# One layer of scan attention and FFN: how the first quarters of x are loaded, normalized and ordered

## The chip, the cores and the metric

The program runs on the 8 NeuronCores of one Trainium2 chip. Each core computes one of 8 sequences (2048 rows of 1024 float32) with its own copy of the weights; the cores exchange nothing. The metric is the device time of the slowest core, in microseconds.

## The reference

```python
def attn(x):                        # x: (T, D) = (2048, 1024) per core, after a LayerNorm
    xn = rms_norm(x)
    M = (xn @ W_m.T).reshape(T, 256, 2, 2)
    M = M / maximum(sqrt(sum(M**2, (-2, -1))), 1e-6)
    S = running products S[t] = M[t] @ M[t-1] @ ... @ M[0]
    h = (S @ v).reshape(T, 512)
    return x + out_scale * (h @ W_proj.T)
x = x + attn(layernorm(x))
y = x + tanh(layernorm(x) @ weight @ aux_weight1 @ aux_weight2 + bias)
```

## The kernel before, in words

The 2048 rows are cut into four quarters (`q`) of four tiles of 128 rows (`jt`). Row `512 q + 256 jj + 2 p + par` lies in partition `p`; the tile's number joins `par` and `jj`. All work is written out by hand: one program per engine, in a fixed order, with semaphores between them. What stands later in an engine's program waits for what stands before it, whether it needs it or not.

For each quarter: x is loaded (`load_first`, lines 218 and 329). VectorE takes mean and variance of each row (`stats_in`; for quarter 3 ScalarE does, `stats_act`, four operations a tile, and VectorE's `stats_in(3, 0, 4)` only waits for all four and prepares two numbers a row). ScalarE makes reciprocal roots (`rstd`), VectorE the products `-mean * rstd` (`stats_out`), and `apply1` writes the normalized tile in bfloat16, on ScalarE, or on VectorE for two tiles of quarter 0. TensorE turns each tile by eight multiplications with the identity (`turn`), ScalarE copies the turned tile out of PSUM (`turned_out`), and TensorE multiplies it with `w_scan` in four jobs of 16 matmuls (`scan_in(q, h, ep)`). ScalarE copies each result and its square out (`m_out`); VectorE adds the squares (`norm_add`, `norm_sum`), ScalarE takes the reciprocal root (`inverse`), VectorE multiplies (`norm_mul`) and then runs the scan over 512 times as a tree: `up_mul`, `up_add` by levels, then `down_mul`, `down_add`, and `leaf_mul`, `leaf_add`. ScalarE's `cast` puts half of the states into bfloat16. The projection (`proj`), the residual, a second LayerNorm on ScalarE and POOL, and the FFN follow.

The three FFN weights are multiplied into one on the chip: `fold1` (eight jobs of TensorE, evicted by `fold1_out`) and `fold2`. These jobs stand between the scan's on TensorE. PSUM has four buffers of two banks; a table (`pe_order`) gives each job the next of them in turn, and a job waits until the one four places before it has been read out.

Loads go on two queues. SP loads quarter 0, later `w_proj`, x a second time, the turns by DMA, and the stores. POOL waits for the first landed piece of quarter 0 and then issues quarter 1, `w_scan` (four pieces of 1 MB, cast from float32 to bfloat16 as they move), the FFN weights, and quarters 2 and 3 when the slots of quarters 0 and 1 are free. The bias is loaded to three partitions and split into three bfloat16 parts by five operations of VectorE (`split_bias`).

Of the kernel before, what the change touches and what calls it, by code (L numbers as in the profile page):

```python
# [1338 lines left out]
```

## Time and profile before

| | us |
|---|---|
| median of the runs shown (257.89 to 259.11) | 258.5 |
| the profiled execution's own time | 258.02 |
| its span on core 0, the slowest | 256.4 |
| spans of the other cores | 252.6 to 256.2 |
| TensorE (PE) busy on core 0 | 216.7 (85%) |
| VectorE (DVE) busy | 200.1 (78%) |
| ScalarE (ACT) busy | 173.5 (68%) |
| GpSimd (POOL) busy | 34.4 (13%) |

The span runs from the first to the last instruction of a core; the device time has 1.6 us around it. A busy share is an average over stages: here the first third of the span, in which x and the weights come in, and the rest, in which TensorE works almost without a pause, have different limits. A row of a timeline gives the start in us from the span's start, the length, the engine, the line of the kernel, the operation, what it writes and reads with shapes, and in brackets how long the engine was idle before it and what ended that. Operations of one engine overlap by about 0.1 us, so the distance from one start to the next is what an operation costs.

### The profile page before, as it was taken

How to read it: one execution, taken by the hardware profiler on the slowest of the kernel's cores; microseconds unless marked ns; L12 is line 12 of the kernel's file. 1: busy time of each engine (PE TensorE's matmuls, PEld its weight loads, DVE VectorE, ACT ScalarE, POOL GpSimd, SP SyncE). 2: the span in 40 equal slices, each digit the busy share in tenths (PEclk: the TensorE clock that was granted, in tenths of full speed). 3: DMA queues.
4: the chain of work that ended last, by engine and by line, in shares of the span. 5: the costliest groups of instructions: out<-in, count | busy, mean ns of one | idle time of the engine just before them, and what ended most of it. 6: DMA issues, size and time to landing. Idle time of an engine off the chain costs nothing.

```text
span 256.4 us, 3632 instructions; the slowest of 8 cores (252.6 to 256.4 us)
## 1 busy us (share of the span) xinstructions
PE 216.7 (85%) x1056; PEld 100.4 (39%) x1056; DVE 200.1 (78%) x331; ACT 173.5 (68%) x250; POOL 34.4 (13%) x61
## 2 busy tenths in 40 slices
PE   0023779599999399999999999999999999999883
PEld 0022234244444144454444444444444444444331
DVE  0389707789997899968999998898999889872143
ACT  1165379834679998999956688769568673457831
POOL 2452000200100000000000042133432110011100
PEclk9999999889999769999999999999999999999998
DMA  4999999999984119708838067243985745434364
GB/s 73 249 190 201 155 174 173 169 305 247 279 153 79 24 42 306 146 2 296 135 64 327 3 196 215 41 46 51 346 219 151 218 124 162 148 143 82 118 212 164
DMA packets 30634, 41.19 MB, mean 161 GB/s; under 512 B 22419, under 2 KB 22419, under 8 KB 30230
## 3 DMA queue, kind: packets, MB, share of 16 engines
q1 hardware_dynamic: 26144, 24.13, 33.8%
q0 software_dynamic: 4176, 16.78, 30.7%
q8 instruction: 9, 0.15, 0.2%
q14 instruction: 11, 0.09, 0.1%
q10 hardware_dynamic: 294, 0.05, 0.1%
HBM read 35.70 MB, written 8.39 MB: 172 GB/s over the span
## 4 chain that ended last, share of the span: by engine, by line
PE 68%; DMA 14%; ACT 9%; issue 4%; POOL 2%; DVE 1%; ACTq 0%; DVEq 0%; SPq 0%; POOLq 0%
PE ps L413 20%; PE ps L476 18%; PE ps L441 11%; DMA ws<-w_scan 10%; PE ps L456 9%; PE ps L427 8%; DMA xs<-x 3%; PE ps L471 2%; PE ps L399 2%; ACT xn L597 1%; ACT xn L595 1%; DMA xnT<-w 1%; ACT w L659 1%; ACT xn L585 1%; POOL xs L332 1%
## 5 line engine op out<-in xcount | busy, mean ns | idle before, releaser
L413 PE MATMUL ps<-xnT,ws 128*128 128x512 bf16 x256 | 60.3, 392 | 9.2 <-DMA ws<-w_scan 6.1
L476 PE MATMUL ps<-w,xnT 128*128 128x512 bf16 x256 | 57.9, 379 | 2.1 <-DMA xnT<-w 2.1
L413 PEld LDWEIGHTS ps<-xnT,ws 128*128 128x128 bf16 x256 | 25.2, 100 | 40.9 <-issue 14.0
L476 PEld LDWEIGHTS ps<-w,xnT 128*128 128x128 bf16 x256 | 24.9, 98 | 32.8 <-issue 3.1
L399 PE MATMUL ps<-ident_sb,xn 128*128 128x128 bf16 x128 | 11.4, 246 | 24.0 <-ACT xn L585 21.9
L427 PE MATMUL ps<-w,w 128*128 128x512 bf16 x128 | 31.3, 403 | 0.0
L456 PE MATMUL ps<-wpb,hT 128*128 128x512 bf16 x128 | 29.9, 379 | 0.0
L441 PE MATMUL ps<-w,w 128*128 128x512 bf16 x128 | 28.8, 379 | 0.0
L617 ACT ACTIVATE ab<-ps 128x1024 f32<-128x1024 f32 x16 | 16.3, 1021 | 13.8 <-PE ps L413 13.8
L689 ACT ACTIVATE bt<-ps 128x1024 f32<-128x1024 f32 x15 | 15.1, 1011 | 10.8 <-PE ps L476 10.8
L351 POOL TENSOR_SCALAR ve<-ss 128x1 f32<-128x1 f32 x16 | 7.0, 436 | 113.0 <-ACT xn L659 69.6
L917 DVE SCALAR_TENSOR_TENSOR ab<-sq,ab 128x2048 f32<-128x2048 f32 x8 | 18.3, 2288 | 3.5 <-ACT sq L628 3.5
L399 PEld LDWEIGHTS ps<-ident_sb,xn 128*128 128x128 bf16 x128 | 9.5, 110 | 27.5 <-issue 25.6
L427 PEld LDWEIGHTS ps<-w,w 128*128 128x128 bf16 x128 | 13.0, 103 | 16.2 <-issue 3.3
L456 PEld LDWEIGHTS ps<-wpb,hT 128*128 128x128 bf16 x128 | 12.5, 98 | 15.1
L441 PEld LDWEIGHTS ps<-w,w 128*128 128x128 bf16 x128 | 12.5, 98 | 14.9
L605 ACT ACTIVATE xnT<-ps 128x1024 bf16<-128x1024 bf16 x16 | 16.2, 1021 | 2.0 <-PE ps L399 2.0
L585 ACT ACTIVATE xn<-xs,bxn,lnr 128x1024 bf16<-128x1024 f32 x14 | 17.2, 1235 | 0.5 <-DVE bxn L885 0.5
L942 DVE TENSOR_TENSOR tmp<-ab 128x1024 f32<-128x1024 f32 (+7 forms) x30 | 17.3, 577 | 0.0
L904 DVE TENSOR_TENSOR sq<-sq 128x1024 f32<-128x1024 f32 x8 | 9.8, 1223 | 8.5 <-ACT sq L621 8.5
L621 ACT ACTIVATE sq<-ps 128x1024 f32<-128x1024 f32 x16 | 16.3, 1021 | 0.0
L867 DVE BATCH_NORM_STATS2 bn<-xs 128x6 f32<-128x512 f32 x12 | 8.2, 687 | 9.6 <-DMA xs<-x 9.6
(88 smaller groups left out, 307.8 us busy)
## 6 DMA issues: line engine op xcount, KB each, us to landing
w<-w_ffn POOLq DMA_DIRECT2D x8, 512.0 KB, 9.5
xs<-x POOLq DMA_DIRECT2D x2, 2048.0 KB, 30.7
xs<-x SPq DMA_DIRECT2D x2, 2048.0 KB, 9.0
y<-xs SPq DMA_DIRECT2D x8, 512.0 KB, 3.5
xs<-x SPq DMA_DIRECT2D x4, 512.0 KB, 10.2
xs<-x POOLq DMA_DIRECT2D x4, 512.0 KB, 10.2
ws<-w_scan POOLq DMA_DIRECT2D x4, 512.0 KB, 20.9
w<-w_ffn1t POOLq DMA_DIRECT2D x2, 1024.0 KB, 34.1
```

The source lines that it names most:

```text
L399: mm = e.transpose(out[:, 128 * g:128 * (g + 1)], xn1[:, jt, 128 * g:128 * (g + 1)], ident[:, :])
L413: mm = e.matmul(pair("m", q, h, ep)[:, 512 * e2:512 * (e2 + 1)], ws[:, job, e2, g, :], xnT[:, q % 2, g, :], start=(g == 0), stop=(g == 7))
L427: mm = e.matmul(pair("f1", eb)[:, 512 * c:512 * (c + 1)], w2[:, eb, k, :], w1[:, k, 512 * c:512 * (c + 1)], start=(k == 0), stop=(k == 7))
L441: mm = e.matmul(pair("f2", cb)[:, 512 * f:512 * (f + 1)], w12[:, k, 128 * cb:128 * (cb + 1)], w3[:, k, 512 * f:512 * (f + 1)], start=(k == ...
L456: mm = e.matmul(pair("p", q, jt)[:, 512 * c:512 * (c + 1)], hT[:, q % 2, kt, jt // 2, 128 * (jt % 2):128 * (jt % 2 + 1)], wpb[:, kt, 512 * ...
L476: mm = e.matmul(pair("f", q, jt)[:, 512 * c:512 * (c + 1)], xnT[:, q % 2, g, 128 * jt:128 * (jt + 1)], w123[:, g, 512 * c:512 * (c + 1)], ...
L585: e.activation(xn1[:, jt, :], xs[:, SLOT1[q], jt, :], AF.Identity, bias=bxn[:, n:n + 1], scale=lnr[:, 1, n:n + 1]).then_inc(xn_ready if q ...
L605: out = e.activation(xnT[:, q % 2, :, 128 * jt:128 * (jt + 1)], src[:, 1024 * (jt % 2):1024 * (jt % 2 + 1)].rearrange("p (g c) -> p g c", ...
L617: e.activation(ab[:, q % 2, 2 * ep:2 * ep + 2, :, h, :], src[:, :].rearrange("p (e a u) -> p e a u", e=2, a=2), AF.Copy)
L621: e.activation(sq[:, h, 2 * ep:2 * ep + 2, :], src[:, :].rearrange("p (e t) -> p e t", e=2), AF.Square).then_inc(sem_free("m", q, h, ep), 1)
L917: e.scalar_tensor_tensor(m, inv.unsqueeze(1).broadcast_to([128, 4, 2, 256]), 1e6, m, OP.min, OP.mult).then_inc(normed, 1)
L942: return step(e.tensor_tensor(t, late[:, :, 1, :].unsqueeze(2).broadcast_to(shape), early[:, 1, :, :].unsqueeze(1).broadcast_to(shape), OP ...
```

## The change

Rows of x are read and stored in another grouping: a partition's two neighbouring rows (`par` 0 and 1) now make one row of 8 KB, and tile `jt` is `2 jj + par`, no longer `2 par + jj`; `column` puts the turned tiles back into the old order for the scan. Quarter 0 comes in two DMAs of 1 MB, quarter 1 in two. On POOL, two pieces of `w_scan` go ahead of quarter 1, and then halves of quarter 1 and pieces of `w_scan` alternate; quarter 3 goes behind all of `w_ffn2`. The products `-mean * rstd` of quarter 0 are made by ScalarE (`shift0`) from a negated mean. VectorE normalizes three of the four tiles of quarter 1, and the bias is split in one piece behind quarter 0. Semaphores count quarters 0 and 1 tile by tile, so `xn_ready` counts from quarter 2 on. TensorE's, ScalarE's and VectorE's orders are new up to the statistics of quarter 3.

```diff
-    x_v = x_d.rearrange("(q jj p par) d -> q p par jj d", q=4, jj=2, p=128, par=2)
+    x_v = x_d.rearrange("(q jj p par) d -> q p jj (par d)", q=4, jj=2, p=128, par=2)
...
+        def column(jt):
+
+            return 128 * (2 * (jt % 2) + jt // 2)
...
-            def load_first(q, jt):
-                e.dma_start(out=xs[:, SLOT1[q], jt, :],
-                            in_=x_v[q, :, jt // 2, jt % 2, :]).then_inc(x_in[q][jt], 16)
+            def load_first(q, jj):
+                e.dma_start(out=piece(xs[:, SLOT1[q]])[:, jj, :],
+                            in_=x_v[q, :, jj, :]).then_inc(x_in[q][2 * jj], 16)
...
-                    e.wait_ge(xn_ready, 12)
+                    e.wait_ge(xn_ready, 8)
...
-                e.wait_ge(xn_ready, 8)
+                e.wait_ge(xn_ready, 4)
                 e.dma_start(out=scalec[:, :], in_=sc_d).then_inc(scale_in, 16)
                 e.dma_start(out=wpn, in_=wp_d).then_inc(wpx_in, 16)
...
-            for jt in range(4):
-                load_first(0, jt)
+            load_first(0, 0)
+            load_first(0, 1)
...
             e.wait_ge(x_in[0][0], 16)
-            for jt in (0, 1, 2):
-                load_first(1, jt)
             load_ws(0)
-            load_first(1, 3)
-            for i in (1, 3, 2):
-                load_ws(i)
+            load_ws(1)
+            load_first(1, 0)
+            load_ws(2)
+            load_first(1, 1)
+            load_ws(3)
             load_w1(0)
             load_w1(1)
             load_w2(0)
             load_first(2)
-            load_w2(1)
+            for i in (1, 2, 3):
+                load_w2(i)
             load_first(3)
-            load_w2(3)
             load_w3(0)
-            load_w2(2)
...
             scan_in(0, 1, 0)
-            scan_in(0, 1, 1)
             turn(1, 2)
             turn(1, 3)
+            scan_in(0, 1, 1)
             scan_in(1, 0, 0)
             scan_in(1, 0, 1)
+            scan_in(1, 1, 0)
             fold1(0)
-            scan_in(1, 1, 0)
+            scan_in(1, 1, 1)
             fold1(1)
-            scan_in(1, 1, 1)
...
+            def shift0(jt):
+
+                e.wait_ge(lnr_ready, jt + 1)
+                e.activation(bxn[:, jt:jt + 1], negm[:, jt:jt + 1], AF.Copy,
+                             scale=lnr[:, 1, jt:jt + 1]).then_inc(ln_ready, 1)
...
-                    xnT[:, q % 2, :, 128 * jt:128 * (jt + 1)],
+                    xnT[:, q % 2, :, column(jt):column(jt) + 128],
...
+            m_out(0, 0, 0)
             rstd(1, 0, 2)
-            apply1(1, 0)
-            m_out(0, 0, 0)
-            apply1(1, 1)
             m_out(0, 0, 1)
             turned_out(1, 0)
+            turned_out(1, 1)
             rstd(1, 2, 4)
-            turned_out(1, 1)
+            apply1(1, 2)
             inverse(0, 0)
-            apply1(1, 2)
             m_out(0, 1, 0)
-            apply1(1, 3)
-            m_out(0, 1, 1)
             turned_out(1, 2)
             turned_out(1, 3)
+            m_out(0, 1, 1)
+            m_out(1, 0, 0)
             inverse(0, 1)
-            m_out(1, 0, 0)
             m_out(1, 0, 1)
+            m_out(1, 1, 0)
+            inverse(1, 0)
             fold1_out(0)
-            inverse(1, 0)
-            m_out(1, 1, 0)
+            rstd(2, 0, 4)
+            apply1(2, 0)
+            m_out(1, 1, 1)
             fold1_out(1)
-            rstd(2, 0, 4)
-            m_out(1, 1, 1)
-            stats_act(3, 0)
             inverse(1, 1)
-            apply1(2, 0)
-            stats_act(3, 1)
-            turned_out(2, 0)
-            stats_act(3, 2)
             apply1(2, 1)
             fold1_out(2)
             apply1(2, 2)
+            turned_out(2, 0)
             fold1_out(3)
+            apply1(2, 3)
             turned_out(2, 1)
-            apply1(2, 3)
+            stats_act(3, 0)
             fold1_out(4)
-            stats_act(3, 3)
-            cast(0)
             turned_out(2, 2)
+            stats_act(3, 1)
             fold1_out(5)
             turned_out(2, 3)
+            stats_act(3, 2)
+            fold1_out(6)
+            cast(0)
+            stats_act(3, 3)
             rstd(3, 0, 4)
-            fold1_out(6)
             fold1_out(7)
...
+                if q == 0:
+                    e.tensor_scalar(negm[:, sl], mv[:, sl, 0], -1.0, None, OP.mult)
...
+            for jt in range(4):
+                stats_in(0, jt, jt + 1)
+            apply1(0, 2)
+            apply1(0, 3)
+            for i in range(5):
+                split_bias(i)
+            residual_factors(0)
             stats_in(1, 0, 2)
-            split_bias(4)
             stats_out(1, 0, 2)
-            residual_factors(0)
+            apply1(1, 0)
+            apply1(1, 1)
             stats_in(1, 2, 4)
             norm_add(0, 0)
+            stats_out(1, 2, 4)
             norm_sum(0, 0)
-            stats_out(1, 2, 4)
+            apply1(1, 3)
             residual_factors(1)
             norm_mul(0, 0)
```

On POOL's queue, in the first loads (`xs<-x` quarters of x, `ws` `w_scan`, `w_43` the first FFN weight, `w` the second), before:

```order
L332 DMA xs<-x 128x1024 x3
L314 DMA ws<-w_scan 128x2048
L332 DMA xs<-x 128x1024
L314 DMA ws<-w_scan 128x2048 x3
L317 DMA w_43<-w_ffn1t 128x4096 x2
L321 DMA w<-w_ffn 128x2048
```

and now:

```order
L328 DMA ws<-w_scan 128x2048 x2
L346 DMA xs<-x 128x2048
L328 DMA ws<-w_scan 128x2048
L346 DMA xs<-x 128x2048
L328 DMA ws<-w_scan 128x2048
L331 DMA w_43<-w_ffn1t 128x4096 x2
```

Before, one tile of quarter 1 stood behind one piece of `w_scan`; now its first half stands behind two and its second half behind three.

On ScalarE, around `inverse(1, 1)` (L627 and L628, now L641 and L642; L617 and L621, now L631 and L635, are `m_out`; L585, now L599, is `apply1`; L595 to L599, now L609 to L613, are `stats_act`; L643, now L657, is `fold1_out`), before:

```order
L576 ACTIVATE lnin<-lnin 128x2x4
L577 ACTIVATE lnr<-lnin 128x2x4
L617 ACTIVATE ab<-ps 128x4x256
L621 ACTIVATE sq<-ps 128x1024
L595 ACTIVATE xn,sx<-xs 128x1024
L596 ACTIVATE mv<-sx 128x1
L597 ACTIVATE xn,ssx<-xs,mv 128x1024
L599 ACTIVATE mv<-ssx 128x1
L627 ACTIVATE sq<-sq 128x512
L628 ACTIVATE sq<-sq 128x512
L585 ACTIVATE xn_49<-xs,bxn,lnr 128x1024
```

and now:

```order
L584 ACTIVATE lnin<-lnin 128x2x4
L585 ACTIVATE lnr<-lnin 128x2x4
L599 ACTIVATE xn_49<-xs,bxn,lnr 128x1024
L631 ACTIVATE ab<-ps 128x4x256
L635 ACTIVATE sq<-ps 128x1024
L657 ACTIVATE w<-ps 128x1024
L641 ACTIVATE sq<-sq 128x512
L642 ACTIVATE sq<-sq 128x512
L599 ACTIVATE xn_49<-xs,bxn,lnr 128x1024
L657 ACTIVATE w<-ps 128x1024
```

The first `apply1` of quarter 2 went ahead of `m_out(1, 1, 1)`, and the first `stats_act` of quarter 3 behind `inverse(1, 1)`.

On ScalarE, around the last `stats_act` of quarter 3 (L637 and L638, now L651 and L652, are `cast(0)`; L605, now L619, is `turned_out`; L576 and L577, now L584 and L585, are `rstd(3, 0, 4)`), before:

```order
L595 ACTIVATE xn,sx<-xs 128x1024
L596 ACTIVATE mv<-sx 128x1
L597 ACTIVATE xn,ssx<-xs,mv 128x1024
L599 ACTIVATE mv<-ssx 128x1
L637 ACTIVATE hT<-S 128x4x255
L638 ACTIVATE hT<-S 128x4
L605 ACTIVATE xnT<-ps 128x8x128
L643 ACTIVATE w<-ps 128x1024
L605 ACTIVATE xnT<-ps 128x8x128
L576 ACTIVATE lnin<-lnin 128x2x4
```

and now:

```order
L657 ACTIVATE w<-ps 128x1024
L651 ACTIVATE hT<-S 128x4x255
L652 ACTIVATE hT<-S 128x4
L609 ACTIVATE xn,sx<-xs 128x1024
L610 ACTIVATE mv<-sx 128x1
L611 ACTIVATE xn,ssx<-xs,mv 128x1024
L613 ACTIVATE mv<-ssx 128x1
L584 ACTIVATE lnin<-lnin 128x2x4
```

The cast, two turned tiles and evictions of `fold1` that stood behind the last statistics now stand ahead of them.

## Rows read from the trace of the kernel before

**Rows 1.** List of cores: span, mean granted TensorE clock.
```profile
core 0: 256.4 us, clock 0.976
core 1: 252.6 us, clock 0.986
```

**Rows 2.** VectorE's timeline on core 1: start, length, engine, line, operation, tiles, idle before.
```profile
35.51 1.23 DVE L904 TENSOR_TENSOR sq<-sq 128x1024 f32<-128x1024 f32 x1 [4.25 <-ACT sq L621]
```

**Rows 3.** VectorE's timeline on core 0, from the first scan work on.
```profile
38.34 1.23 DVE L904 TENSOR_TENSOR sq<-sq 128x1024 f32<-128x1024 f32 x1 [7.07 <-ACT sq L621]
...
51.78 2.29 DVE L917 SCALAR_TENSOR_TENSOR ab<-sq,ab 128x2048 f32<-128x2048 f32 x1 [1.55 <-ACT sq L628]
...
73.62 0.16 DVE L885 SCALAR_TENSOR_TENSOR bxn<-mv,lnr 128x4 f32<-128x4 f32 x1
...
74.75 1.22 DVE L904 TENSOR_TENSOR sq<-sq 128x1024 f32<-128x1024 f32 x1
...
76.08 0.69 DVE L910 SCALAR_TENSOR_TENSOR sq<-sq 128x512 f32<-128x512 f32 x1
...
79.08 2.29 DVE L917 SCALAR_TENSOR_TENSOR ab<-sq,ab 128x2048 f32<-128x2048 f32 x1 [0.65 <-ACT sq L628]
...
98.60 0.16 DVE L876 TENSOR_SCALAR lnin<-mv 128x4 f32<-128x4 f32 x1
...
112.29 1.23 DVE L904 TENSOR_TENSOR sq<-sq 128x1024 f32<-128x1024 f32 x1 [1.25 <-ACT sq L621]
```

**Rows 4.** TensorE's timeline on core 0.
```profile
26.35 4.95 PE L413 MATMUL ps<-xnT,ws 128*128 128x512 bf16 x16 [2.90 <-DMA ws<-w_scan]
...
61.86 3.62 PE L413 MATMUL ps<-xnT,ws 128*128 128x512 bf16 x16
...
88.82 6.13 PE L427 MATMUL ps<-w,w 128*128 128x512 bf16 x16
...
118.18 7.07 PE L441 MATMUL ps<-w,w 128*128 128x512 bf16 x32
```

**Rows 5.** Line 314 (`load_ws`): operations, first and last start, time to landing.
```profile
L314 POOL DMA_DIRECT2D ws<-w_scan x4: 548/557/573, 11.7 to 13.9; - x4
...
DMA to landing us min/median/max: 14.3/20.9/25.0
```

**Rows 6.** VectorE's timeline on core 0, statistics and shifts.
```profile
19.84 0.81 DVE L897 TENSOR_SCALAR xn<-xs,lnr,bxn 128x1024 bf16<-128x1024 f32 x1
...
23.57 0.69 DVE L867 BATCH_NORM_STATS2 bn<-xs 128x6 f32<-128x512 f32 x1
...
26.81 0.69 DVE L1054 CAST bias<-brow 32x1024 bf16<-32x1024 f32 x1
```

**Rows 7.** ScalarE's timeline on core 0.
```profile
72.48 1.02 ACT L617 ACTIVATE ab<-ps 128x1024 f32<-128x1024 f32 x1 [1.04 <-PE ps L413]
...
74.31 1.06 ACT L595 ACTIVATE xn<-xs 128x1024 bf16<-128x1024 f32 x1
...
77.28 0.61 ACT L627 ACTIVATE sq<-sq 128x512 f32<-128x512 f32 x1
...
78.53 1.23 ACT L585 ACTIVATE xn<-xs,bxn,lnr 128x1024 bf16<-128x1024 f32 x1
...
91.52 1.24 ACT L585 ACTIVATE xn<-xs,bxn,lnr 128x1024 bf16<-128x1024 f32 x1
...
92.65 1.02 ACT L643 ACTIVATE w<-ps 128x1024 bf16<-128x1024 f32 x1
...
93.55 1.06 ACT L595 ACTIVATE xn<-xs 128x1024 bf16<-128x1024 f32 x1
...
96.53 1.04 ACT L637 ACTIVATE hT<-S 128x1020 bf16<-128x1020 f32 x1
```

**Rows 8.** Busy time by stretch; last two columns: DMA engines' share and GB/s.
```profile
14.00:16.00 2.00, 0.00 (x0) 0.00 (x0) 1.75 (x7) 1.25 (x3) 2.00 (x4) 1.00 0.94 176
54.00:56.00 2.00, 2.00 (x11) 0.87 (x9) 1.90 (x3) 0.79 (x1) 0.00 (x0) 1.00 0.96 346
```

More of the change, by code:

```diff
@@ L137, in build_nc @@
         bxn = tile("bxn", [128, 16])
+        negm = tile("negm", [128, 4])
         s1 = tile("s1", [128, 16])
@@ L154, in build_nc @@
         turned = sem("tile_turned")
-        x_in = [[sem(f"x_in{q}_{jt}") for jt in range(4)] for q in range(2)]
+        x_in = [[half for half in (sem(f"x_in{q}_0"), sem(f"x_in{q}_1")) for _ in range(2)]
+                for q in range(2)]
         x_in += [[sem(f"x_in{q}")] * 4 for q in (2, 3)]
@@ L167, in build_nc @@
         var_ready, lnr_ready, ln_ready = sem("var_ready"), sem("lnr_ready"), sem("ln_ready")
-        xn0_ready = [sem(f"xn0_ready{jt}") for jt in range(4)]
+        xn01_ready = [[sem(f"xn{q}_ready{jt}") for jt in range(4)] for q in range(2)]
         xn_ready = sem("xn_ready")
@@ L202, in xslot, with rows, piece @@
             return (xs[:, SLOT2[q]] if q < 2 else xthird if q == 2 else xlast)[:, jt, :]
+        def rows(d_v, q, jt):
+            return d_v[q, :, jt // 2, D * (jt % 2):D * (jt % 2 + 1)]
+        def piece(t):
+            return t.rearrange("p (jj par) d -> p jj (par d)", jj=2)
+        def column(jt):
+            return 128 * (2 * (jt % 2) + jt // 2)
         def xn2(n):
@@ L228, in load_second @@
                     wait_full(e, "m", 3, 1, 1)
-                e.dma_start(out=(xs[:, SLOT2[q]] if q < 2 else xthird).rearrange(
-                    "p (par jj) d -> p par jj d", par=2), in_=x_v[q]).then_inc(x2_in[q], 16)
+                e.dma_start(out=piece(xs[:, SLOT2[q]] if q < 2 else xthird),
+                            in_=x_v[q]).then_inc(x2_in[q], 16)
             def load_wp():
-                e.wait_ge(xn_ready, 8)
+                e.wait_ge(xn_ready, 4)
                 e.dma_start(out=scalec[:, :], in_=sc_d).then_inc(scale_in, 16)
@@ L260, in store @@
                         sl = slice(512 * c, 512 * c + 512)
-                        e.dma_start(out=y_v[q, :, jt // 2, jt % 2, sl],
+                        e.dma_start(out=rows(y_v, q, jt)[:, sl],
                                     in_=xslot(q, jt)[:, sl]).then_inc(y_out[q], 16)
@@ L893, in residual_factors, with apply1 @@
                                             OP.mult, OP.mult))
-            def apply1(jt):
-                e.wait_ge(ln_ready, jt + 1)
-                e.tensor_scalar(xn1[:, jt, :], xs[:, SLOT1[0], jt, :], lnr[:, 1, jt:jt + 1],
-                                bxn[:, jt:jt + 1], OP.mult, OP.add).then_inc(xn0_ready[jt], 1)
+            def apply1(q, jt):
+                n = 4 * q + jt
+                e.wait_ge(ln_ready, n + 1)
+                if q >= 1:
+                    e.wait_ge(turned, n - 3)
+                e.tensor_scalar(xn1[:, jt, :], xs[:, SLOT1[q], jt, :], lnr[:, 1, n:n + 1],
+                                bxn[:, n:n + 1], OP.mult, OP.add).then_inc(xn01_ready[q][jt], 1)
             def norm_add(q, h):
```

66 lines of the change are left out of this document (24 added, 42 removed), and 4 rows, old and new, of the table order.

## The prediction

> **What bounds the kernel now.** I read the list of cores first [rows 1]: core 0 ends last, after 256.4 us, core 1 first, after 252.6. Then VectorE's timeline from the first scan work on. That work, `norm_add(0, 0)`, starts at 38.34 us on core 0 and at 35.51 on core 1 [rows 2, 3], 2.8 apart, and the ends are 3.8 apart: a core that starts VectorE's chain later ends later. From 38.34 on VectorE works almost without a pause; its waits in these rows are 0.65 us before 79.08 and 1.25 before 112.29. Last, TensorE's timeline [rows 4]. It waits for the weights `ws` (2.90 us before 26.35), runs slowly after a pause (4.95 us for 16 matmuls that take 3.62 at 61.86; again 6.13 at 88.82), and starts `fold2(0)` at 118.18. TensorE's early pauses look like the loss, but it cannot use what it saves: in the stretch up to `fold2(0)` it is fed by quarters of x that VectorE and ScalarE prepare in a fixed order. So I follow five points of VectorE's program, all on core 0 [rows 3]: K = `norm_add(0, 0)` at 38.34, N = `norm_mul(0, 1)` at 51.78, O = `stats_out(2)` at 73.62, M = `norm_add(1, 1)` at 74.75, S = `stats_in(3)` at 98.60. The changed orders touch every stretch between them but N to O, in which VectorE has no wait to lose.
>
> **Term 1, up to K: -1.2 us.** In the new order VectorE does `stats_in(1, 2, 4)` before `norm_add(0, 0)`, so K waits for the second half of quarter 1 of x. Ahead of that half lie 2 MB of quarter 0, three of the four 1 MB pieces of `w_scan` and the first half: the same bytes that before lay ahead of the end of the third `ws` piece. The last of the four landed at 13.9 + 25.0 = 38.9, the first at 11.7 + 14.3 = 26.0 [rows 5]; four transfers of about 3.2 us lie between, so the third landed at about 35.7 (an estimate). The statistics of two tiles take 26.81 - 23.57 = 3.2 [rows 6]. At the old rate of loading K is at 38.9, +0.6: the upper bound. The lower one is where loading no longer matters. TensorE could have begun at 26.35 - 2.90 = 23.45 [rows 4]; then follow 4.95 for `scan_in(0, 0, 0)`, 1.83 for its eviction (72.48 to 74.31 [rows 7]), 0.7 for `rstd(1, 0, 2)` and hand-overs (an estimate), two shifts of 0.81 on VectorE [rows 6] and 3.2 for the statistics: 35.8, or -2.5. Quarter 1 was read in 4 KB rows when the engines moved 176 GB/s, against 346 later for 2 MB of x at a time [rows 8]; 8 KB rows can help that stretch and not the casts of `ws` beside it. I take 37.1, a little under the middle.
>
> The Trainium skill (DMA: Bandwidth & Descriptors, Rules for kernel authors) asks for 128 partitions and at least 1 MiB in each DMA for full bandwidth, which speaks for the new pieces; by it K would stand at the lower bound and the sum 1.3 us lower. The same skill (Perfetto Trace Analysis, DMA Optimizations) says that smaller pieces let work start sooner, which speaks against two DMAs for four: by it the first statistics start later. The rows agree with the first in direction (176 GB/s with 512 KB a DMA, 346 with 2 MB); the second is off the path as long as K waits for the half of quarter 1.
>
> The parts before K cost nothing else. Splitting the bias goes behind the shifts of quarter 0, where VectorE waits for quarter 1 anyway; were quarter 1 there at once, the split's five operations would still end before the lower bound's 35.8. The four products `-mean * rstd` that ScalarE now makes replace four hand-overs to VectorE. Three more shifts on VectorE (0.81 each) lie under waits. `scan_in(1, 1, 0)` ahead of `fold1(0)` on TensorE moves nothing, since VectorE reads its result only at M. The second loads of x and the stores keep their bytes and their places in SP's order; I count nothing for them.
>
> **Term 2, K to N: +1.4.** Behind K ScalarE now has, in order: `apply1(1, 2)` from K + 1.4 (one `norm_add` and the hand-over), `inverse(0, 0)`, `m_out(0, 1, 0)`, two evictions of turned tiles, and then `m_out(0, 1, 1)` and `m_out(1, 0, 0)` ahead of `inverse(0, 1)`. By the distances in ScalarE's rows [rows 7]: 1.13 + 1.25 + 1.83 + 2 x 0.90 puts the last turned tile at K + 7.4; `scan_in(1, 0, 0)` needs it and takes 3.45; its eviction 1.83, the inverse 1.25, hand-overs 0.3: N = K + 14.2. If `scan_in(0, 1, 1)`, which starts after a pause, takes 4.95, N = K + 15.7. Before it was 13.44. So +0.8 to +2.3; I take +1.4, nearer the first, as the pause is short.
>
> **Term 3, O to M: +2.2.** ScalarE now does `apply1(2, 0)` ahead of `m_out(1, 1, 1)`, and it can begin only after O. So M = O + 1.13 + 1.83 + hand-overs of 0.4 = O + 3.4, against 1.13 before. VectorE has two short operations there and then stands still.
>
> **Term 4, M to S: +4.2.** S waits until ScalarE has made all four statistics of quarter 3. Before, one of the four stood ahead of `inverse(1, 1)`; now all stand behind it, with two more evictions of turned tiles, two of `fold1` and the cast in front of the last. `inverse(1, 1)` starts when `norm_sum(1, 1)` ends (76.77, that is M + 2.0 [rows 3]) and frees ScalarE 1.25 later, at M + 3.3. Then come three shifts (1.13), five `fold1` and four turned evictions (0.90), four statistics (96.53 - 93.55 = 2.98) and one cast (1.04) [rows 7]: 24.5 us. S = M + 28.0 with hand-overs. VectorE needs 98.60 - 74.75 - 0.65 = 23.2 for its own work from M to S; it will idle 4.8 us. Against 23.85 before that is +4.2. Its lower bound would be -0.65 (the wait before 79.08 gone, none new), if ScalarE were not late. It is late by plain addition, so I do not take that end into the sum; it is a rival.
>
> **Term 5, behind S: -0.6.** From S on orders are as before. `apply1(3, 0)` frees TensorE at about S + 3.9, where it has idled for some 8 us, so `scan_in(2, 0, 1)` runs as slowly as the row at 88.82 (6.13 [rows 4]), and `fold2(0)` starts 19.3 after S, against 118.18 - 98.60 = 19.6 before. If it runs faster, VectorE's wait of 1.25 before 112.29 goes too. So -0.3 to -1.3.
>
> **Queues.** On POOL the last quarter's load goes behind two more pieces of `w_ffn2`, about 6.4 us later at 3.2 each; its first reader, `stats_act(3, 0)`, comes only some 10 us after M, near 87. SP's load of `w_proj` waits for the same event under a new count and stays tens of microseconds ahead of the projection.
>
> **Sum.** -1.2 + 1.4 + 2.2 + 4.2 - 0.6 = +6.0 on the profiled execution's 258.0 (span 256.4 and 1.6 around it): **264.0 us**. That execution lies 0.5 under the median of the runs, 258.5, inside their spread; I correct nothing. With the terms' ends: -2.5 + 0.8 + 2.2 + 4.2 - 1.3 = +3.4 (261.4) and +0.6 + 2.3 + 2.2 + 4.2 - 0.3 = +9.0 (267.0).
>
> **Rivals.** (1) *Loading runs at 346 GB/s from the start.* Then quarter 0 comes earlier too, by an estimated 2 us, K falls to about 33.8 (-4.5), and the other terms at +0.8 + 2.2 + 4.2 - 1.0 leave +1.7: 259.7. The slow 176 [rows 8] speaks for room, the casts between the halves against it. The skill's 1 MiB rule above would do this. Chance 0.20.
> (2) *ScalarE is not late at S, and the time falls.* The place is VectorE's wait for the fourth statistic of quarter 3; it decides whether ScalarE needs more or less than 23.2 us from M. With -0.65 instead of +4.2, the wait before 112.29 gone (-1.25) and loading as in (1): -4.5 + 0.8 + 2.2 - 0.65 - 1.25 = -3.4, 254.6; if ScalarE also has `m_out(1, 1, 1)` out in time, 252.4. For it: before, ScalarE ended the fourth statistic at 96.5, 2 us ahead of S. Against it: the 24.5 us above. Chance 0.08.
> (3) *TensorE's new pauses cost more than one slow job.* Two further jobs on the path at 6.13 instead of 3.45 add 5.4: 269. The places are `scan_in(0, 1, 1)` with its successor and `fold1(4)`; it decides whether pauses of 2 to 4 us are long enough to slow the jobs behind them so far. Chance 0.10.
> The forecast keeps 0.62.
>
> **Numbers.** A measurement of this kernel can tell about 2%, 5.2 us: under 253.3 or over 263.7. The forecast lies just above that line, so of its 0.62 I put 0.36 beyond it; with rival 3 slower has 0.46. Rival 2's lower case gives faster 0.05. The rest, 0.49, is no change that can be told. The range 258.5 to 267.0 takes in the forecast's two ends and rival 1, 0.82 together; the forecast's own is 261.4 to 267.0.
>
> **What would show it.** K between 35.8 and 38.9, waiting for x and not for ScalarE. `norm_add(1, 1)` about 3.4 after `stats_out(2)`, after a wait on ScalarE's square. An idle of 4 to 5 us on VectorE before `stats_in(3)`, ended by ScalarE's last statistic, where there was none. TensorE idle before `turn(3, 0)`, and `fold2(0)` some 6 us later than 118.2. If VectorE arrives at S without waiting, the forecast is wrong; if K is under 35, term 1 is.

## The result, and the profile after

The changed kernel takes **261.9 us** (median; 261.1 to 262.4) against 258.4 of the kernel before: a ratio of 1.0123, 95% interval 1.0097 to 1.0149. It is slower by 1.2%, which at the 2% line is no change. All medians and ratios of times here are of executions in which no die of the chip ran at a lower clock than the other. The prediction was 264.0 with a range of 258.5 to 267.0. The direction and terms 2 to 4 hold; term 5 came out at twice its size, within its ends; term 1 missed, in its size and in what K waits for.

The list of cores of the changed kernel (span, mean granted TensorE clock), the first and the last to end, against [rows 1]:

```profile
core 2: 256.7 us, clock 0.970
...
core 6: 260.3 us, clock 0.965
```

The profiled execution is the one of 261.92, so the slowest span, 3.9 us longer than before, is the whole difference to the profiled 258.02. VectorE's timeline on core 6, the rows that answer to [rows 3]:

```profile
30.65 0.16 DVE L899 SCALAR_TENSOR_TENSOR bxn<-mv,lnr 128x2 f32<-128x2 f32 x1 [2.79 <-ACT lnr L585]
...
32.44 0.68 DVE L877 BATCH_NORM_STATS2 bn<-xs 128x6 f32<-128x512 f32 x1
...
35.60 1.23 DVE L921 TENSOR_TENSOR sq<-sq 128x1024 f32<-128x1024 f32 x1
...
50.32 2.29 DVE L934 SCALAR_TENSOR_TENSOR ab<-sq,ab 128x2048 f32<-128x2048 f32 x1 [2.66 <-ACT sq L642]
...
72.15 0.15 DVE L899 SCALAR_TENSOR_TENSOR bxn<-mv,lnr 128x4 f32<-128x4 f32 x1
...
75.62 1.23 DVE L921 TENSOR_TENSOR sq<-sq 128x1024 f32<-128x1024 f32 x1 [2.26 <-ACT sq L635]
...
103.67 0.17 DVE L888 TENSOR_SCALAR lnin<-mv 128x4 f32<-128x4 f32 x1 [4.43 <-ACT mv L613]
...
116.20 1.23 DVE L921 TENSOR_TENSOR sq<-sq 128x1024 f32<-128x1024 f32 x1 [0.16 <-ACT sq L635]
```

So K = 35.60, N = 50.32, O = 72.15, M = 75.62, S = 103.67. Each bracket names ScalarE (ACT): VectorE now waits for it ahead of K, at N, at M and at S. ScalarE's timeline on core 6 shows why:

```profile
28.22 1.02 ACT L631 ACTIVATE ab<-ps 128x1024 f32<-128x1024 f32 x1 [6.16 <-PE ps L421]
...
30.04 0.21 ACT L584 ACTIVATE lnin<-lnin 128x4 f32<-128x4 f32 x1
...
63.24 0.63 ACT L641 ACTIVATE sq<-sq 128x512 f32<-128x512 f32 x1 [7.35 <-DVE sq L927]
...
69.46 0.21 ACT L584 ACTIVATE lnin<-lnin 128x8 f32<-128x8 f32 x1 [3.96 <-DVE lnin L889]
...
72.46 1.24 ACT L599 ACTIVATE xn<-xs,bxn,lnr 128x1024 bf16<-128x1024 f32 x1 [2.49 <-DVE bxn L899]
73.61 1.00 ACT L631 ACTIVATE ab<-ps 128x1024 f32<-128x1024 f32 x1
...
77.75 0.63 ACT L641 ACTIVATE sq<-sq 128x512 f32<-128x512 f32 x1 [1.31 <-DVE sq L927]
...
103.36 0.20 ACT L613 ACTIVATE mv<-ssx 128x1 f32<-128x1 f32 x1
```

The first two rows are `m_out(0, 0, 0)` and, behind it, `rstd(1, 0, 2)`, for which VectorE stands still until 30.65. The middle rows show ScalarE idle for 7.35, 3.96 and 2.49 us; `m_out(1, 1, 1)` (73.61) stands behind `apply1(2, 0)` (72.46), though TensorE had its result ready from about 60.8. The last is the end of the fourth statistic of quarter 3, the event that S waits for. ScalarE's busy time ahead of M and from M to S (length, busy time and count, granted clock, DMA share, GB/s), first before on core 0, then now on core 6:

```profile
55.00:74.00 19.00, 10.95 (x14) 1.00 0.93 245
74.70:98.60 23.90, 22.71 (x39) 0.86 0.41 92
```

```profile
55.00:75.00 20.00, 6.02 (x9) 0.99 0.99 217
75.60:103.70 28.10, 25.46 (x41) 0.86 0.50 116
```

Before, it worked 11.0 us of the 19.0 ahead of M; now it works 6.0 of 20.0 there, and 25.5 of 28.1 from M to S. Work was moved out of a stretch with idle time into one in which its queue sets S. TensorE's timeline on core 6, against [rows 4]:

```profile
22.20 9.38 PE L421 MATMUL ps<-xnT,ws 128*128 128x512 bf16 x32 [1.33 <-ACT xnT L619]
...
38.44 1.05 PE L407 MATMUL ps<-ident_sb,xn 128*128 128x128 bf16 x16 [1.70 <-ACT xn L599]
39.33 3.62 PE L421 MATMUL ps<-xnT,ws 128*128 128x512 bf16 x16
...
76.68 5.99 PE L435 MATMUL ps<-w,w 128*128 128x512 bf16 x16
...
107.78 1.01 PE L407 MATMUL ps<-ident_sb,xn 128*128 128x128 bf16 x8 [8.32 <-ACT xn L599]
108.58 5.42 PE L421 MATMUL ps<-xnT,ws 128*128 128x512 bf16 x16
```

Its first scan job starts at 22.20 instead of 26.35, and `fold2(0)` at 122.09 instead of 118.18. The pause of 8.32 us before `turn(3, 0)` is S's delay seen from TensorE.

The first job no longer waits for `ws`; it waits for the last turned tile of quarter 0. Before, its successor on core 0 waited for `ws` as well:

```profile
32.59 3.61 PE L413 MATMUL ps<-xnT,ws 128*128 128x512 bf16 x16 [1.29 <-DMA ws<-w_scan]
```

So the chain that ends in K now begins with the first megabyte of quarter 0, here in VectorE's first row on core 6:

```profile
9.84 0.69 DVE L877 BATCH_NORM_STATS2 bn<-xs 128x6 f32<-128x512 f32 x1 [9.84 <-DMA xs<-x]
```

On each of the eight cores K follows the same row of that core by 25.1 to 26.9 us.

### The profile page after: what moved, and what is told of

The parts are those of the page before. It is cut to its first block, busy times and chain, and to the rows that moved or that the text cites. A ratio compares the mean times of both kernels' runs of the same rounds, so it can differ in the third digit from the quotient of the medians.

```text
span 260.3 us, 3635 instructions; the slowest of 8 cores (256.7 to 260.3 us)
## 1 busy us (share of the span) xinstructions
PE 218.5 (84%) x1056; PEld 100.9 (39%) x1056; DVE 201.8 (78%) x334; ACT 170.8 (66%) x251; POOL 32.9 (13%) x59
## 4 chain that ended last, share of the span: by engine, by line
PE 52%; ACT 17%; DVE 13%; issue 11%; DMA 5%; ACTq 0%; DVEq 0%; SPq 0%
PE ps L484 17%; PE ps L421 12%; PE ps L449 11%; PE ps L464 9%; DMA xs<-x 3%; ACT xnT L619 3%; DVE bn L877 2%; DVE bn L878 2%; PE ps L479 2%; ACT xn L611 2%; ACT xn L599 2%; ACT sq L635 2%; ACT xn L609 2%; PE ps L407 2%; DVE tmp L959 1%
## 5 line engine op out<-in xcount | busy, mean ns | idle before, releaser
L421 PE MATMUL ps<-xnT,ws 128*128 128x512 bf16 x256 | 61.5, 399 | 3.2 <-ACT xnT L619 3.2
L421 PEld LDWEIGHTS ps<-xnT,ws 128*128 128x128 bf16 x256 | 25.7, 102 | 35.8 <-issue 9.8
L407 PE MATMUL ps<-ident_sb,xn 128*128 128x128 bf16 x128 | 11.8, 252 | 32.2 <-ACT xn L599 25.4
L631 ACT ACTIVATE ab<-ps 128x1024 f32<-128x1024 f32 x16 | 16.3, 1020 | 16.0 <-PE ps L421 16.0
L360 POOL TENSOR_SCALAR ve<-ss 128x1 f32<-128x1 f32 x16 | 7.7, 478 | 125.8 <-ACT xn L673 82.5
L599 ACT ACTIVATE xn<-xs,bxn,lnr 128x1024 bf16<-128x1024 f32 x11 | 13.5, 1238 | 4.5 <-DVE bxn L899 4.3
L635 ACT ACTIVATE sq<-ps 128x1024 f32<-128x1024 f32 x16 | 16.4, 1022 | 0.0
L619 ACT ACTIVATE xnT<-ps 128x1024 bf16<-128x1024 bf16 x16 | 16.0, 1020 | 0.5 <-PE ps L407 0.5
L1000 DVE TENSOR_TENSOR ab<-ab,tmp 128x1024 f32<-128x1024 f32 (+6 forms) x28 | 12.9, 460 | 2.0 <-DVE tmp L959 0.5
## 6 DMA issues: line engine op xcount, KB each, us to landing
xs<-x POOLq DMA_DIRECT2D x2, 2048.0 KB, 33.6
```

The source lines that it names most:

```text
L407: mm = e.transpose(out[:, 128 * g:128 * (g + 1)], xn1[:, jt, 128 * g:128 * (g + 1)], ident[:, :])
L421: mm = e.matmul(pair("m", q, h, ep)[:, 512 * e2:512 * (e2 + 1)], ws[:, job, e2, g, :], xnT[:, q % 2, g, :], start=(g == 0), stop=(g == 7))
L599: e.activation(xn1[:, jt, :], xs[:, SLOT1[q], jt, :], AF.Identity, bias=bxn[:, n:n + 1], scale=lnr[:, 1, n:n + 1]).then_inc(xn01_ready[q][ ...
L619: out = e.activation(xnT[:, q % 2, :, column(jt):column(jt) + 128], src[:, 1024 * (jt % 2):1024 * (jt % 2 + 1)].rearrange("p (g c) -> p g ...
L631: e.activation(ab[:, q % 2, 2 * ep:2 * ep + 2, :, h, :], src[:, :].rearrange("p (e a u) -> p e a u", e=2, a=2), AF.Copy)
L635: e.activation(sq[:, h, 2 * ep:2 * ep + 2, :], src[:, :].rearrange("p (e t) -> p e t", e=2), AF.Square).then_inc(sem_free("m", q, h, ep), 1)
```

## The experiments

All edits are to the changed kernel. The table gives the starts and distances in us from VectorE's and TensorE's timelines, as medians of the eight cores of each profiled execution; N to O was 21.8 throughout, and from `fold2(0)` to the end 138.2 to 139.0. The time is the median of three to twelve executions, the ratio is to the kernel before on the same chip (medians there 258.3 to 258.7), with a 95% interval. Only e10 is told from the kernel before by the 2% line, as slower; the intervals of e4, e5, e6, e7 and e8 cross that line.

| kernel | K | K to N | O to M | M to S | S to fold2(0) | time | ratio |
|---|---|---|---|---|---|---|---|
| before | 36.9 | 13.14 | 1.13 | 24.05 | 18.6 | 258.4 | 1 |
| changed | 33.9 | 14.72 | 3.47 | 28.06 | 18.4 | 261.9 | 1.0123 (1.0097 to 1.0149) |
| e1_stats_early | 34.0 | 14.72 | 3.47 | 24.29 | 19.8 | 259.6 | 1.0041 (1.0017 to 1.0065) |
| e2_mout_early | 34.1 | 14.72 | 1.13 | 28.05 | 18.0 | 259.6 | 1.0044 (1.0015 to 1.0074) |
| e3_inverse_early | 34.1 | 13.60 | 3.47 | 28.06 | 18.6 | 261.2 | 1.0111 (1.0074 to 1.0149) |
| e4_rstd_early | 33.2 | 16.16 | 3.47 | 28.06 | 19.0 | 263.2 | 1.0198 (1.0157 to 1.0238) |
| e4b_rstd_one | 32.2 | 15.80 | 3.47 | 28.06 | 18.6 | 261.6 | 1.0125 (1.0101 to 1.0148) |
| e5_rows4k | 35.0 | 14.72 | 3.47 | 28.06 | 18.2 | 263.5 | 1.0207 (1.0176 to 1.0238) |
| e6_x_first | 35.6 | 14.72 | 3.47 | 28.06 | 18.1 | 263.8 | 1.0223 (1.0188 to 1.0257) |
| e10_rows4k_x_first | 38.0 | 14.72 | 3.47 | 28.05 | 18.2 | 267.3 | 1.0356 (1.0317 to 1.0395) |
| e7_three_orders | 33.6 | 13.60 | 1.12 | 24.05 | 17.7 | 253.7 | 0.9825 (0.9796 to 0.9853) |
| e8_x3_early | 33.4 | 13.60 | 1.12 | 21.33 | 19.3 | 253.0 | 0.9793 (0.9767 to 0.9819) |

**The statistics of quarter 3 (term 4).**

```diff
 stats_act(3, 1)
-fold1_out(5)
-turned_out(2, 3)
 stats_act(3, 2)
-fold1_out(6)
-cast(0)
 stats_act(3, 3)
+turned_out(2, 3)
+fold1_out(5)
 rstd(3, 0, 4)
-fold1_out(7)
+fold1_out(6)
 apply1(3, 0)
 apply1(3, 1)
+cast(0)
+fold1_out(7)
```

> The changed kernel with only ScalarE's order between the third statistic of quarter 3 and apply1(3, 1) altered: the last two evictions of fold1 that stood ahead of the fourth statistic, the last turned tile and the cast now stand behind it. Theory (ScalarE's backlog at S): 3 x 0.90 + 1.04 = 3.7 us less work ahead of the fourth statistic, so stats_in(3) moves from 103.7 to about 99.9, where VectorE arrives at 99.2 without waiting for anything else; its idle of 4.4 us falls to under 1. TensorE gets scan_in(2, 0, 0) about 6 us later (95.8 to about 101.7) but turn(3, 0) about 2.5 us earlier, and its pause of 8.3 us before turn(3, 0) is gone. Time 3.5 to 4.8 us lower: 257.1 to 258.4. Rival (TensorE sets the end there, and what is saved at S comes back as a later scan_in(2, 0, 0)): stats_in(3) earlier all the same, fold2(0) within 1 us of 122.1, time 261 to 262.

VectorE's row at S, then TensorE's first job of quarter 2, both on core 4:

```profile
100.06 0.17 DVE L888 TENSOR_SCALAR lnin<-mv 128x4 f32<-128x4 f32 x1 [0.64 <-ACT mv L613]
```

```profile
102.41 5.47 PE L421 MATMUL ps<-xnT,ws 128*128 128x512 bf16 x16 [8.36 <-ACT w L657]
```

VectorE's wait at S fell to 0.64 us and M to S by 3.77, to within 0.3 of the 24.05 of before: the wait is ScalarE's backlog. The time fell by 2.3, less than the 3.5 to 4.8 expected. The rest is what the rival said, in part: the pause was not removed but moved ahead of `scan_in(2, 0, 0)` (8.36 us, then 5.47 for a job of 3.62), and S to `fold2(0)` grew from 18.4 to 19.8.

**The eviction `m_out(1, 1, 1)` (term 3).**

```diff
 fold1_out(0)
+m_out(1, 1, 1)
 rstd(2, 0, 4)
 apply1(2, 0)
-m_out(1, 1, 1)
 fold1_out(1)
```

> The changed kernel with only m_out(1, 1, 1) put back ahead of the third quarter's square root on ScalarE, where ScalarE idles 4.0 us anyway. Theory (terms 3 and 4 add): norm_add(1, 1) comes about 1.2 us behind stats_out(2) instead of 3.5, inverse(1, 1) frees ScalarE 2.3 us earlier, and since ScalarE's queue from there sets stats_in(3), that too comes 2.3 us earlier (103.7 to 101.4); time 2.3 us lower, 259.6. Rival (the gain is swallowed at stats_in(3), because the load of quarter 3 or another fixed point holds ScalarE): norm_add(1, 1) earlier, stats_in(3) within 0.7 us of 103.7, time within 0.8 of 261.9.

VectorE's rows at O, M and S on core 1:

```profile
71.98 0.15 DVE L899 SCALAR_TENSOR_TENSOR bxn<-mv,lnr 128x4 f32<-128x4 f32 x1
...
73.11 1.22 DVE L921 TENSOR_TENSOR sq<-sq 128x1024 f32<-128x1024 f32 x1
...
101.15 0.17 DVE L888 TENSOR_SCALAR lnin<-mv 128x4 f32<-128x4 f32 x1 [4.43 <-ACT mv L613]
```

O to M is 1.13 again and M to S unchanged, with the same wait of 4.43 at S: nothing is swallowed there, as ScalarE's whole queue moves with M. The time fell by 2.3, as expected. Terms 3 and 4 add.

**The inverse (term 2).** `inverse(0, 1)` goes back ahead of `m_out(1, 0, 0)`:

```diff
 m_out(0, 1, 1)
+inverse(0, 1)
 m_out(1, 0, 0)
-inverse(0, 1)
 m_out(1, 0, 1)
```

> The changed kernel with only inverse(0, 1) put back ahead of m_out(1, 0, 0) on ScalarE. Theory (term 2 is the eviction ahead of the inverse): norm_mul(0, 1) starts when norm_sum(0, 1) plus one inverse are done, about 49.1 instead of 50.3; K to N falls from 14.7 to 13.5, and every later point of VectorE moves by the same 1.2, as no row shows VectorE waiting between N and O. Time 1.2 us lower, 260.7. Rival (it is TensorE's scan_in(1, 0, 0) that binds, not the order): norm_mul(0, 1) earlier, but the next waits on TensorE take it back, O within 0.4 us of 72.2, time within 0.5 of 261.9.

K to N fell by 1.12 to 13.60 on every core and N to O stayed. So 1.12 of the 1.58 by which the medians of K to N had grown is this eviction. The time, 0.7 lower, is inside the intervals.

**What K waits for (term 1).**

```diff
+rstd(1, 0, 2)
 m_out(0, 0, 0)
-rstd(1, 0, 2)
 m_out(0, 0, 1)
+rstd(1, 2, 4)
 turned_out(1, 0)
 turned_out(1, 1)
-rstd(1, 2, 4)
```

> The changed kernel with only two of ScalarE's square roots moved: rstd(1, 0, 2) ahead of m_out(0, 0, 0) and rstd(1, 2, 4) ahead of the first two evictions of turned tiles. Theory (K is bound by ScalarE, where rstd(1, 0, 2) stands behind the eviction of the first scan job, and not by the loading of x): the shifts of the first half of quarter 1 start about 28.8 instead of 31.0; then norm_add(0, 0) is bound by m_out(0, 0, 1), which ends at 33.8, so K moves from 35.6 to about 33.9; behind it ScalarE's own queue gives back part, N moves by about 0.7, time 0.7 us lower, 261.2. Rival (K waits for the second half of quarter 1 of x, as term 1 has it): the shifts start earlier, stats_in(1, 2, 4) then waits for the DMA, and K stays within 0.5 us of 35.6; time unchanged.

VectorE on core 2, the slowest; then ScalarE's second `rstd`; then TensorE's next pause; then TensorE's busy time and granted clock in two stretches:

```profile
31.15 0.69 DVE L877 BATCH_NORM_STATS2 bn<-xs 128x6 f32<-128x512 f32 x1 [0.62 <-DMA xs<-x]
...
34.32 1.23 DVE L921 TENSOR_TENSOR sq<-sq 128x1024 f32<-128x1024 f32 x1
```

```profile
34.44 0.21 ACT L584 ACTIVATE lnin<-lnin 128x4 f32<-128x4 f32 x1 [1.33 <-DVE lnin L889]
```

```profile
38.04 1.18 PE L407 MATMUL ps<-ident_sb,xn 128*128 128x128 bf16 x16 [2.93 <-ACT xn L599]
```

```profile
38.00:40.00 2.00, 1.96 (x19) 0.71 1.01 164
40.00:42.00 2.00, 2.00 (x7) 0.50 0.98 172
```

K came earlier, so ScalarE's order is what held it in the changed kernel; x is only 0.6 us behind. But the time rose by 1.3. On this core the pause before `turn(1, 2)` grew from 1.70 to 2.93 us, the granted clock fell to 0.50 (1.2 of 2.4 GHz), and `scan_in(0, 1, 1)` kept its eviction waiting until 44.33, 5.3 us after its start at 39.01. K to N was 16.7 on four cores, where this pause was 2.42 to 3.15 us, and 15.3 to 15.6 on the others, where it was 1.49 to 2.35. The next run put the second `rstd` back:

> The changed kernel with rstd(1, 0, 2) alone moved ahead of m_out(0, 0, 0); rstd(1, 2, 4) stays behind the two turned tiles. In the run with both moved, K came earlier, but ScalarE waited 1.3 us at the second rstd with the turned tiles behind it, and on the late cores TensorE's pause before turn(1, 2) grew from 1.7 to 2.9 us, after which the granted clock was 0.50 and scan_in(0, 1, 1) took 5.3 us instead of 3.6. Theory (that slow job turned the gain into a loss): with the second rstd back, the pause stays under 2 us on most cores, scan_in(0, 1, 1) takes 3.6, K is 1.3 us earlier than in the changed kernel on the late cores, N about 0.9 earlier, time about 0.9 lower, 261.0. Rival (an earlier K only lengthens K to N, since ScalarE's queue sets N): K earlier, N within 0.4 us, time within 0.5 of 261.9.

TensorE on core 3, the slowest:

```profile
37.44 1.05 PE L407 MATMUL ps<-ident_sb,xn 128*128 128x128 bf16 x16 [2.01 <-ACT xn L599]
38.33 3.62 PE L421 MATMUL ps<-xnT,ws 128*128 128x512 bf16 x16
```

The slow job is gone and the loss with it. K came 1.7 earlier in the median than in the changed kernel, N 0.8, and the time fell by only 0.3, which the intervals can't tell from none. So K moves with this `rstd`, and two thirds of the gain are given back before N: K to N depends on ScalarE's queue too, and shortening the way to K alone does little.

**The loading (term 1).** Three runs undo the new pieces, the new order, and both. In e5 each half of 1 MB is read as two DMAs, and what waits for a half waits for both:

```diff
-e.dma_start(out=piece(xs[:, SLOT1[q]])[:, jj, :], in_=x_v[q, :, jj, :])
+for par in range(2):
+    e.dma_start(out=xs[:, SLOT1[q], 2 * jj + par, :],
+                in_=x_v[q, :, jj, D * par:D * (par + 1)])
```

and in e6 POOL's order is

```diff
+load_first(1, 0)
+load_first(1, 1)
 load_ws(0)
 load_ws(1)
-load_first(1, 0)
 load_ws(2)
-load_first(1, 1)
 load_ws(3)
```

> The changed kernel in its own loading order, with each 1 MB half of the first two quarters of x read again as two DMAs of 512 KB in 4 KB rows. Theory R (the form of the pieces made the loading faster than term 1 assumed: before, four 512 KB pieces of x took some 2.0 to 3.2 us each on POOL's queue, and the halves of the changed kernel 3.2 to 3.5 per 1 MB): the second half of quarter 1 lands about 4 us later (about 34 on the late cores instead of 30.5), stats_in(1, 2, 4) then waits for x, K of the latest core goes from 35.6 to about 37.6, and the time rises by about 2, to 264. Theory O (the order, weights and halves alternating, did it): landings within 1 us of the changed kernel's, K unchanged, time 261.5 to 262.3.

> The changed kernel in its own pieces, with both halves of quarter 1 loaded ahead of all four pieces of w_scan. Theory R (the form of the pieces is what counts): the same bytes land at the same rate, so the fourth piece of w_scan and all that follows land as in the changed kernel (33.5 and 46.3 on core 6); the first piece of w_scan comes third, at about 23.6 instead of 17.5, TensorE's first scan job starts about 1.5 us later and K goes to about 37.1; time 1.5 us higher, 263.4. Theory O (alternating made the loading faster): the fourth piece of w_scan lands some 4 us later too, and K goes to 38 or more; time 264 or more.

> Both loading changes undone at once: the halves of quarters 0 and 1 as pairs of 512 KB DMAs in 4 KB rows, and quarter 1 ahead of all of w_scan; the orders of the engines stay those of the changed kernel. Alone the small pieces made the second piece of w_ffn1 land 2.1 us later (median of the cores, 44.1 to 46.2) and the other order 0.9 (45.0); before it landed at 49.0. Theory A (the two add): 47.1, K about 2.4 later than in the changed kernel, time 264 to 265. Theory B (small pieces cost more where several of them follow each other, as the 176 GB/s in the stretch from 14 to 16 us of before suggests): 48.5 to 49.5, the stretch from 14 to 18 us at about 170 GB/s instead of the 287 to 328 of large pieces in this order, K 4 later or more, time 266 or more.

TensorE's first scan jobs with x first, in large pieces (e6, core 3) and in small ones (e10, core 2); the lengths are cut off where the view ends:

```profile
24.99 7.21 PE L421 MATMUL ps<-xnT,ws 128*128 128x512 bf16 x25 [4.62 <-DMA ws<-w_scan]
```

```profile
26.92 9.60 PE L425 MATMUL ps<-xnT,ws 128*128 128x512 bf16 x31 [5.78 <-DMA ws<-w_scan]
```

The second half of quarter 1 landed at 28.5 us in the changed kernel (median of the cores; 30.4 on the slowest) and at 30.2 with small pieces. The second piece of `w_ffn1` landed at 44.2 (in other executions with this loading up to 45.0); with small pieces at 46.2, with x first at 45.0, with both at 46.6; before at 49.0. K rose by 1.1, 1.7 and 4.1. So neither the pieces nor the order alone did it (theories R and O of e5 both fail on the size; e6 went as its theory R says).

Most of what the small pieces cost arises in quarter 0. In e5 VectorE's first statistics begin at 9.3 us in the median of the cores, in the changed kernel at 7.9 (up to 8.4 in other executions with this loading), and POOL, which waits for the same first megabyte, issues its first load at 9.8 instead of 8.4. Counted from that issue, the second half of quarter 1 lands after 20.6 us, against 20.0.

In K the two more than add, because with x first TensorE waits for `ws`: 4.62 us, then 5.78. The first piece of `w_scan` lands at 15.5 in the changed kernel, well ahead of TensorE's first job; in e6 it lands at 22.1 and in e10 at 24.5, and K is 2.4 later in e10 than in e6, as this piece is. On the slowest cores e10 has K at 40.6. Theory A was nearer on the landing, theory B right on K and the time. B's reason falls, though: e10 on core 2 in the stretch from 14 to 18 us (time, then each engine's busy time, granted clock, DMA share, GB/s):

```profile
14.00:16.00 2.00, 1.01 (x8) 0.78 (x8) 1.79 (x7) 1.72 (x5) 2.00 (x5) 1.00 1.01 186
16.00:18.00 2.00, 1.01 (x8) 0.77 (x8) 1.54 (x6) 1.82 (x5) 0.65 (x2) 1.00 0.95 363
```

4 KB rows in DMAs of 512 KB moved 363 GB/s in the second row, and 106 to 381 (median 297) on the eight cores in the stretch of the first. The 176 of [rows 8] is not the rate of such rows. Why before moved 176 there stays open; so does what makes up the 2.4 us that e10 lands ahead of before.

e5b, timed once, tells rows from partitions:

> As the run with 4 KB rows, but the two DMAs of 512 KB of each half split it by partitions, 64 each, and keep rows of 8 KB. Tells the row from the size of a DMA. Row: landings as in the changed kernel (second half of quarter 1 about 27 to 30.5, K 32.3 to 35.6). Size of the DMA: landings as with 4 KB rows, about 4 us later.

The half landed at 33.0, 4.5 later than in the changed kernel and 2.8 later than with 4 KB rows on 128 partitions; counted from POOL's first issue (10.4) it took 22.7 us. K was 37.3 and the one time 267.8. So in this one execution 8 KB rows by themselves are not the gain: with half the partitions the same bytes land later still.

**The orders together.** e7 repairs the three places at once, using ScalarE's idle time ahead of `inverse(1, 1)`:

```diff
+inverse(0, 1)
 m_out(1, 0, 0)
-inverse(0, 1)
...
 fold1_out(0)
+m_out(1, 1, 1)
+fold1_out(1)
 rstd(2, 0, 4)
+fold1_out(2)
 apply1(2, 0)
-m_out(1, 1, 1)
-fold1_out(1)
+apply1(2, 1)
 inverse(1, 1)
-apply1(2, 1)
-fold1_out(2)
 apply1(2, 2)
...
 stats_act(3, 1)
 fold1_out(5)
-turned_out(2, 3)
 stats_act(3, 2)
-fold1_out(6)
-cast(0)
+turned_out(2, 3)
 stats_act(3, 3)
 rstd(3, 0, 4)
-fold1_out(7)
+fold1_out(6)
 apply1(3, 0)
 apply1(3, 1)
+cast(0)
+fold1_out(7)
```

> The changed kernel with three repairs of ScalarE's order at once: inverse(0, 1) ahead of m_out(1, 0, 0); m_out(1, 1, 1) and the first two fold1 evictions ahead of or around rstd(2, 0, 4), in ScalarE's idle time; apply1(2, 1) ahead of inverse(1, 1), and fewer evictions ahead of the fourth statistic of quarter 3. Theory (the terms add): K to N 13.6 instead of 14.7 (as measured alone), O to M 1.13 instead of 3.47 (as measured alone), M to S about 23.9 instead of 28.05, S to fold2(0) about 18.4 as now; together 7.6 us, 254.4. Rival (the terms do not add, because TensorE, which was fed earlier, becomes the bound after S): the stretch from S to fold2(0) grows by 2 us or more, as it grew from 18.4 to 19.8 in the run with the statistics alone; time 256.5 or more.

VectorE at S on core 4, the slowest:

```profile
96.53 0.17 DVE L888 TENSOR_SCALAR lnin<-mv 128x4 f32<-128x4 f32 x1 [0.41 <-ACT mv L613]
```

253.7 against 254.4 expected: the terms add, S to `fold2(0)` did not grow, and with the new loading kept this is faster than both kernels. e8 goes on from there: `load_first(3)` right behind `load_first(2)` on POOL, `stats_act(3, 0)` ahead of `inverse(1, 0)`, and on VectorE `stats_in(3, 0, 4)` between the two products of `up_half_mul(1, ...)` and `stats_out(3, 0, 4)` between the two sums behind them. ScalarE's order from `m_out(1, 1, 1)` to the last statistic differs a little from e7 as well, and these moves were not tried one by one.

> The three repairs, and besides: POOL loads quarter 3 of x right behind quarter 2, ahead of three pieces of w_ffn2; ScalarE makes the first statistic of quarter 3 ahead of inverse(1, 0), where it idles 7.35 us; VectorE does stats_in(3) one product earlier and stats_out(3) one sum earlier. Theory (ScalarE's backlog is the whole of the loss between M and fold2(0)): quarter 3 lands at about 61.5 instead of 71, the four statistics are done about M + 21, VectorE does not wait for them, TensorE starts turn(3, 0) about 2.5 us earlier relative to S, and fold2(0) comes 2 us or more before that of the three repairs alone: 252 to 253. Rival (VectorE is the bound from S on, so TensorE's head start only turns into waits): fold2(0) earlier, but the stretch from fold2(0) to the end grows from 138.3 by as much; time as with the three repairs, within 1 us.

VectorE at S and TensorE before `turn(3, 0)`, on core 3, the slowest:

```profile
93.32 0.17 DVE L888 TENSOR_SCALAR lnin<-mv 128x4 f32<-128x4 f32 x1
```

```profile
98.82 1.01 PE L407 MATMUL ps<-ident_sb,xn 128*128 128x128 bf16 x8 [4.81 <-ACT xn L599]
```

VectorE no longer waits at S (which stands one product, two operations of VectorE, earlier, hence 21.33). `fold2(0)` comes 1.1 us earlier after K than in e7 and not 2, since TensorE still pauses 4.81 us, and 0.5 is lost again behind it. **253.0 us**, 2.1% under the kernel before and 3.3% under the changed one (0.9793 / 1.0123), is the best of these runs; its lead of 0.7 over e7 is not sure, as the two intervals overlap.

## Why the prediction was right and where it was wrong

| term | predicted | measured on the slowest cores | what the runs showed |
|---|---|---|---|
| 1, up to K | -1.2 | 35.60 - 38.34 = -2.74 | wrong size, wrong wait |
| 2, K to N | +1.4 | 14.72 - 13.44 = +1.28 | e3 takes 1.12 of it back |
| N to O | 0 | 21.83 - 21.84 | |
| 3, O to M | +2.2 | 3.47 - 1.13 = +2.34 | e2 takes 2.34 back |
| 4, M to S | +4.2 | 28.05 - 23.85 = +4.20 | e1 takes 3.77 back, e7 all but 0.2 |
| 5, S to fold2(0) | -0.6 | 18.42 - 19.58 = -1.16 | within its ends |
| sum | +6.0 | +3.91 | span and time +3.9 |

**Term 1 failed** at the step "K waits for the second half of quarter 1 of x". It waited for ScalarE: `stats_in(1, 2, 4)` starts at 32.44 without a DMA in its bracket, and the 2.79 us ahead of it are for a `rstd` that stands behind `m_out(0, 0, 0)`. That is the chain written down as the lower bound, 35.8; it came out at 35.60, since its first job began 1.25 earlier than taken (22.20, not 23.45) and its result left 6.02 later, not 4.95. The value in the middle came from carrying the spacing of before's landings over to the new order: a half of x at about 35.7, where it landed at 30.4. The rate read from [rows 8] was no price of the rows either. The size of what was missed shows in e10: with the engines' new orders and both loading changes undone, K stands 4.1 later in the median and 4.95 on the slowest core, so the new loading was worth over 4 us and not the 1.8 between the upper bound and the value taken. What it was worth came by way of TensorE's first scan jobs, which had waited for `ws` before and no longer do; the prediction let that wait go only in its lower bound. The kernel before has its first piece of `w_scan` at 24.3, much like e10, but K at 36.9 and not 38.0; so the new engine orders seem to cost about 1 us of K, which no run tested alone. The mark set for the term, K under 35, was not crossed on core 6; it is the wait, not the mark, that shows the step wrong. The total stayed inside the forecast's own range because this lower bound, named but not believed, had gone into the range's lower end, 261.4.

The Trainium skill (DMA: Bandwidth & Descriptors, Rules for kernel authors) asks for 128 partitions and at least 1 MiB a DMA; by it K would have stood at the lower bound. The trace agrees in direction: K stood there, at 35.60, and with 64 partitions (e5b) the half of x landed 4.5 us later; but undoing the large pieces alone moved K by only 1.1 us (e5), so they are not all of it. The Trainium skill (Perfetto Trace Analysis, DMA Optimizations) says that DMAs split into smaller chunks may let some start sooner; the first statistics began at 7.9 us in the median of the cores and at 8.3 before, so no run here shows a loss by larger ones.

**Terms 2 to 4** hold in mechanism and size, and each was moved alone. In term 2 the choice rested on the short pause before `scan_in(0, 1, 1)`; it was 1.70 us and the job took 3.62, while e4 shows the other end, where the pause was 2.93. In term 4 the addition of ScalarE's rows gave 24.5 us behind `inverse(1, 1)`; ScalarE was free of it at 79.0 and wrote the last statistic at 103.4 to 103.6.

**Term 5** was mis-sized by 0.6: `scan_in(2, 0, 1)` took 5.42 and not 6.13, and the wait of 1.25 at 112.29 [rows 3] was 0.16 at 116.20. With the 1.5 of term 1 this is the whole of the 2.1 us between forecast and result; no two errors hid each other.

Of the rivals, the second is excluded by the 4.43 us at S. The first, fast loading, has a number near what came, since K fell by 2.7 of its 4.5, but not its reason: quarter 0's first statistics began 0.4 us earlier in the median and not 2, and what went is the wait for `ws`. The third did not decide here, as the job behind the 1.70 us pause ran at full speed and the slow one at 76.68 is hidden behind ScalarE, but its mechanism is what made e4 slower than the changed kernel.
